# A bias as three bf16 rows, and four changes of order and shared passes, in a fused attention and feed-forward kernel on 8 cores

## The chip, the cores and the metric

The kernel runs on the 8 cores of one Trainium2 chip, each with its own share of the batch and no exchange between them. The metric is the device time of one execution in microseconds (us), that of the slowest core; lower is better. All times below are of this kind or come from one profiled execution.

## The reference, cut to what matters

Input `x` is 32 sequences of 32 rows with 256 features; each core takes 4 sequences, that is 128 rows. Everything is fp32. Cut to its structure:

```python
# layer 1: conditioned attention, 16 heads of 16
xn  = rms_norm(x, g_norm) * (1 + scale) + shift
q, k, v = split(xn @ W_qkv);  q, k = rms_norm(q, g_q), rms_norm(k, g_k)
o   = softmax(q k^T / 4) v;   o = o + o @ W_out
# layer 2: causal attention, 16 heads of 16, with biases
q, k, v = split(o @ w_qkv.T + b_qkv)
x   = x + softmax(q k^T / 4 + causal) v @ w_out.T + b_out
# layer 3: conditioned block, 16 heads of 128, feed-forward of 1024
y   = x + gate1 * (attention(ln(x) * (1 + scale1) + shift1) @ out_w + out_b)
y   = y + gate2 * (gelu((ln(y) * (1 + scale2) + shift2) @ ffn_w1 + b1) @ ffn_w2 + b2)
# layer 4: quantised feed-forward of 704
def bitlinear(x, w):
    xs = 127 / clip(max(abs(x), -1), 1e-5);  xq = clip(round(x * xs), -128, 127) / xs
    ws = 1 / clip(mean(abs(w)), 1e-5);       wq = clip(round(w * ws), -1, 1) / ws
    return xq @ wq.T
gate, up = split(bitlinear(rmsnorm(y) * norm_weight, w_gate_up))
out = x + bitlinear(relu(gate) ** 2 * up, w_down)
```

## The kernel before, in words

The 128 rows of a core are one tile, so there are no loops over data: the program is one long sequence for each engine, written by hand, tied together by named semaphores. SP issues the 27 loads in a fixed order at the start (`loads`, L206 to L244) and later one half of the result; ScalarE issues the other. In the order of the loads stand the small weights of layers 1 and 2 (with `b_v2`, the values' bias of layer 2, one row of 256), `rows` (biases spread over all partitions), and then the large ones: the four groups of `w_qkv` of layer 3 (1.5 MB each) with `wgu`, `w_out` and `wdn` between them, and the feed-forward weights.

TensorE's program (`@block.tensor`) sets the order of everything. `keep_warm(n, b)` (L330) puts n products of zeros with 512 columns each into a bank that isn't used then.

- Layer 1: sum of squares, scale and shift, keys, queries and values, then `scores(1)`, with the sums of the squared queries between its halves. ScalarE copies and squares the queries, fills the first of four blocks of `vblk` with values (`fill_values(1, 0, 1)`, L682), waits for TensorE's sums, makes the inverse root `qr` (L655, L657) and fills the other three blocks (L685). Then it does the exponentials (L693). The scores are multiplied by `qr` beside that, one half by GpSimd (L293), one by VectorE (L848), and VectorE transposes the probabilities (L853).
- Layer 2: the product with the values' bias (L454: a row of ones by the row `b_v2`, in fp32) opens the accumulation in `v_ps[1]`; then come `scores(2)` and the two fp32 products with the values' weights (L459), which close it (`v_made2`). ScalarE (between its two exponentials) and VectorE (L859) copy the values into `vblk`.
- GpSimd adds the output bias to x (L302), waits for `rows` and adds a bias to shift1 (L305), and does a few passes for later residuals.
- Layer 3: four groups g of four heads. For each, TensorE runs `project_qk(g)` (which first waits for the load of its group), `attend(g - 1)`, `project_v(g)`, `head_scores(g)` and `project_out(g - 1)`. ScalarE keeps keys and values, VectorE the queries (`keep_q`, L931), does the softmax (`soft_heads`) and keeps the attention's output (`keep_a`, L969). Between these, the weights of layer 4 are prepared: ScalarE sums their absolute values (`weight_size`, L719), TensorE spreads a sum to all partitions with a product of one or two columns (`sizes_spread(j)`, L568: j = 0 for `w_gate_up` ahead of group 2, j = 1 for `w_down` ahead of group 3), VectorE makes mean, inverse and step of it (`unit(j)`, L978 to L987) and rounds and caps the weights in three passes a piece (`quantise`, L996 to L1004).
- After group 3 comes the second layer norm: TensorE multiplies for gate2 (`ada(2, 2, 4)`), runs `keep_warm(6, 7)` and then the two transposes of L480; after them come the feed-forward products in eight column blocks (L597) and back (L615). The products of block m go to bank `HF_BANKS[m % 6]`.
- Layer 4: VectorE forms z in two halves of 128 columns (L1035, L1037, L1058). ScalarE squares and sums beside it (L776, L778) and takes a root (L781). VectorE reduces z to its largest size (L1063) and combines it with the root (L1067), inverts, scales and rounds to bf16 (L1069 to L1073). TensorE transposes, multiplies (`gu_ps`); ScalarE and VectorE form `hid` in two halves of 352 columns (L1093 to L1098); VectorE takes the maximum of each half (L1102), caps it (L1105), inverts it (L1107), and then, for columns 0 to 383 and 384 to 703, scales (L1112) and rounds (L1115) to bf16. TensorE transposes three blocks of each (L634), VectorE caps these (L1118), TensorE multiplies (L640), and L1123 adds x and gives the result.

Within each engine the instructions run in the order written. A read behind a write on the same engine has a wait on a semaphore too.

Of the kernel before, what the change touches and what calls it, by code (L numbers as in the profile page):

```python
# [14 lines left out]
ALU = mybir.AluOpType  # L15
# [22 lines left out]
NEG = -1e30  # L38
VW = HD + 1
# [30 lines left out]
def build(nc, a, out):  # L70
    with ExitStack() as ctx:
# [33 lines left out]
        eps5, eps6 = sb("eps5", [P, 1]), sb("eps6", [P, 1])  # L105
# [28 lines left out]

        K1, Q1, V1 = range(3)
# [17 lines left out]
        rg, hid = qkv2_room[:, 0:F], qkv2_room[:, F:2 * F]  # L153
# [31 lines left out]
        wsum_ps = bank(5, cols=3)  # L185
# [64 lines left out]
        def _(pool):  # L250
            G = nc.gpsimd

            G.memset(warm[:, :], 0.0).then_inc(sem("warm_set"), 1)  # L253
            G.memset(eps6[:, :], 1e-6).then_inc(sem("eps_set"), 1)
            G.memset(eps5[:, :], 1e-5).then_inc(sem("eps_set"), 1)
            G.memset(ones[:, :], 1.0).then_inc(sem("ones_set"), 1)
            pool.wait_ge(sem("ones_set"), 1)
# [3 lines left out]
            pool.wait_ge(sem("ones_set"), 1)  # L261
            G.affine_select(blk[:, :].rearrange("p (h d) -> p h d", d=HD), ones[:, :].rearrange("p (h d) -> p h d", d=HD),
                            pattern=[[-HD, P // HD], [0, HD]], compare_op=ALU.is_ge, fill=0.0, base=0, channel_multiplier=1
                            ).then_inc(sem("blk_lower"), 1)
            pool.wait_ge(sem("blk_lower"), 1)
# [15 lines left out]
            G.memset(causalb[:, :], 0.0).then_inc(sem("causal_zeroed"), 1)  # L281
            pool.wait_ge(sem("causal_zeroed"), 1)
# [39 lines left out]
        def _(pe):  # L322
# [12 lines left out]
            pe.wait_ge(sem("warm_set"), 1)  # L335
            keep_warm(7, 7)

            pe.wait_ge(sem("ones_set"), 1)
# [225 lines left out]
            def sizes_spread(j):  # L564
                pe.wait_ge(sem("wsum_made"), (2, 3)[j])
                pe.wait_ge(sem("vh_kept"), 2 + j)
                cols = (slice(0, 2), slice(2, 3))[j]
                mm(wsum_ps[:, cols], ones[:, :], wsum[:, cols], start=True, stop=True).then_inc(sem("wsum_spread"), 1)  # L568
# [6 lines left out]
            for g in range(1, NG):  # L575
                if g >= 2:
                    sizes_spread(g - 2)
# [11 lines left out]
            ada(2, 2, 4).then_inc(sem("mod_made_gate2"), 1)  # L589

# [12 lines left out]
            for m in range(KF):  # L603
                if HF_BANKS[m % 6] == 6:
# [12 lines left out]
            keep_warm(10, 7)  # L617
# [11 lines left out]
            keep_warm(13, 7)  # L629
# [15 lines left out]
        def _(act):  # L645
# [13 lines left out]
            act.wait_ge(sem("eps_set"), 2)  # L659
# [121 lines left out]
            f(q8[:, 0:1], q8[:, 0:1], ACT.Sqrt, bias=q8[:, 9:10], scale=1.0 / D).then_inc(sem("std3_made"), 1)  # L781
# [4 lines left out]
            f(rg[:, FH:F], rg[:, FH:F], ACT.Square).then_inc(sem("relu_squared"), 1)  # L786
            act.wait_ge(sem("result"), 2)
# [3 lines left out]
        def _(dve):  # L791
# [183 lines left out]
            def unit(j):  # L975
                dve.wait_ge(sem("wsum_spread"), j + 1)
                if j == 0:
                    mark("wgu_sum0", V.tensor_copy(wstat[:, 2:3], wsum_ps[:, 0:1]).then_inc(sem("vector_steps"), 1))  # L978
                    dve.wait_ge(sem("vector_steps"), at["wgu_sum0"])
                    mark("wgu_sum", V.tensor_tensor(wstat[:, 0:1], wsum_ps[:, 1:2], wstat[:, 2:3], ALU.add).then_inc(sem("vector_steps"), 1))  # L980
# [207 lines left out]
```

## Time and profile before

| what | value |
|---|---|
| median of 3 runs | 93.61 us (93.09 to 93.72) |
| the profiled execution | 92.63 us |
| its span, slowest core (core 5) | 90.7 us |
| spans of the 8 cores | 89.9 to 90.7 us |
| busy in the span | TensorE products 81.9 us, VectorE 57.2, ScalarE 33.2, GpSimd 16.5 |
| read from HBM | 18.52 MB |

The span runs from a core's first to its last instruction; the execution's time has 1.93 us more around it. Rows give start and length in us from the span's start, then engine, line and operation. PE is TensorE, PEld its weight loads, DVE VectorE, ACT ScalarE, POOL GpSimd. An fp32 product shows as two matmuls. "[0.33 <-ACT qT L711]" behind a row is idle time ahead of it and what ended it; in the chain, "issue" is time in which nothing that the profile shows was waited for.

### The profile page before, as it was taken

Reading aid. Unit: us, or ns where it says so; the run is one execution under the profiler, and the core shown is the slowest. Engines: PE = TensorE matmul, PEld = TensorE weight load, DVE = VectorE, ACT = ScalarE, POOL = GpSimd, SP = SyncE. Lnnn points to the kernel's source line nnn. Section 1 sums busy time; section 2 is a strip of 40 time slices with the busy share of each in tenths; the row PEclk is TensorE's granted clock in tenths of the full one; section 3 lists DMA queues with packets and bytes.
Section 4 is the critical chain, followed back from the end, with each engine's and each line's share of the span. In section 5 each row is a group of like instructions: output and inputs, shape, how many; then the busy total and the mean of one; then the engine's idle time right before and its main releaser. Section 6 shows DMA issues by size and latency. Waiting matters only on the chain.

```text
span 90.7 us, 2053 instructions; the slowest of 8 cores (89.9 to 90.7 us)
## 1 busy us (share of the span) xinstructions
PE 81.9 (90%) x807; PEld 63.5 (70%) x807; DVE 57.2 (63%) x157; ACT 33.2 (37%) x83; POOL 16.5 (18%) x43
## 2 busy tenths in 40 slices
PE   5999989889988899999999999999998999959670
PEld 1587868678856697697699769966883999525140
DVE  0675058613866743286287779998768963787970
ACT  5120558433430414359506540503007585306000
POOL 6686406802400032000000000000000740000000
PEclk9999999999999999999999999999999999999995
DMA  1989989999999999999999999930000000000002
GB/s 43 165 240 327 263 255 347 399 315 359 325 305 363 337 336 329 341 369 331 298 385 345 320 314 347 314 141 4 0 0 0 7 0 0 0 0 0 4 0 58
DMA packets 4043, 18.78 MB, mean 207 GB/s; under 512 B 577, under 2 KB 962, under 8 KB 2754
## 3 DMA queue, kind: packets, MB, share of 16 engines
q1 hardware_dynamic: 3890, 18.59, 63.3%
q8 instruction: 6, 0.10, 0.5%
q10 hardware_dynamic: 144, 0.07, 0.3%
q14 instruction: 3, 0.02, 0.1%
HBM read 18.52 MB, written 0.13 MB: 206 GB/s over the span
## 4 chain that ended last, share of the span: by engine, by line
PE 69%; DVE 17%; ACT 5%; issue 5%; DVEq 0%; POOL 0%; POOLq 0%
PE ps L327 30%; PE ps L548 6%; PE ps L333 5%; PE ps L597 4%; PE ps L615 4%; PE ps L537 3%; ACT vblk L668 3%; PE ps L502 2%; PE ps L527 2%; PE ps L417 2%; PE ps L399 2%; PE ps L557 1%; PE ps L474 1%; PE ps L355 1%; PE ps L459 1%
## 5 line engine op out<-in xcount | busy, mean ns | idle before, releaser
L327 PE MATMUL ps<-xmT,w_qkv_g 128*128 128x128 f32 x112 | 13.4, 278 | 0.0
L333 PE MATMUL ps<-warm 128*128 128x512 bf16 x41 | 12.0, 434 | 1.1 <-POOL warm L253 1.1
L327 PEld LDWEIGHTS ps<-xmT,w_qkv_g 128*128 128x128 f32 x112 | 12.8, 192 | 0.1
L333 PEld LDWEIGHTS ps<-warm 128*128 128x128 bf16 x41 | 4.3, 108 | 5.5 <-issue 1.4
L735 ACT ACTIVATE kh<-ps,pack 128x128 f32<-128x128 f32 x16 | 4.6, 368 | 9.2 <-PE ps L327 7.2
L327 PE MATMUL ps<-w_qkv_g,xmT 128*128 128x512 f32 x16 | 7.6, 599 | 0.0
L316 POOL TENSOR_TENSOR xc<-mod,rows 128x256 f32<-128x256 f32 x1 | 1.4, 1430 | 33.3 <-DVE mod L875 33.3
L327 PE MATMUL ps<-ada_w,cond_rep 128*128 128x256 f32 (+1 forms) x28 | 6.4, 357 | 0.0
L548 PE MATMUL ps<-w_out,aT 128*128 128x256 f32 x24 | 5.9, 388 | 0.0
L931 DVE TENSOR_TENSOR qh<-ps,pack 128x512 f32<-128x512 f32 x4 | 2.8, 690 | 4.3 <-PE ps L327 4.3
L548 PEld LDWEIGHTS ps<-w_out,aT 128*128 128x128 f32 x24 | 4.4, 190 | 1.0 <-issue 0.5
L960 DVE STREAM_TRANSPOSE hpT<-hpr 32x128 f32<-32x128 f32 x16 | 4.8, 303 | 0.3
L327 PEld LDWEIGHTS ps<-ada_w,cond_rep 128*128 128x128 f32 x28 | 4.6, 192 | 0.5
L742 ACT ACTIVATE vh<-ps 128x512 f32<-128x512 f32 x4 | 2.4, 597 | 5.4 <-PE ps L327 5.4
L537 PE MATMUL ps<-hpT,vh 128*128 128x128 f32 x32 | 4.2, 275 | 0.0
L327 PEld LDWEIGHTS ps<-w_qkv_g,xmT 128*128 128x128 f32 x16 | 2.7, 190 | 2.0 <-issue 1.9
L655 ACT ACTIVATE rstd<-mv,eps 128x1 f32<-128x1 f32 x2 | 0.6, 295 | 9.4 <-DVE mv L901 9.4
L537 PEld LDWEIGHTS ps<-hpT,vh 128*128 128x128 f32 x32 | 4.0, 192 | 0.1
L597 PE MATMUL ps<-xmT,w_ff 128*128 128x128 f32 x32 | 3.8, 277 | 0.2 <-DVE xmT L913 0.2
L597 PEld LDWEIGHTS ps<-xmT,w_ff 128*128 128x128 f32 x32 | 3.6, 192 | 0.4 <-issue 0.4
L615 PE MATMUL ps<-w_ff,w_qkv 128*128 128x128 f32 x32 | 3.7, 275 | 0.0
L615 PEld LDWEIGHTS ps<-w_ff,w_qkv 128*128 128x128 f32 x32 | 3.7, 192 | 0.0
(190 smaller groups left out, 156.0 us busy)
## 6 DMA issues: line engine op xcount, KB each, us to landing
w_qkv_g<-in_w_qkv SPq DMA_DIRECT2D x4, 1536.0 KB, 28.2
w_out<-in_w_out SPq DMA_DIRECT2D x2, 1024.0 KB, 33.1
w_ff<-in_w_ff SPq DMA_DIRECT2D x2, 1024.0 KB, 39.9
ada_w<-in_ada_w SPq DMA_DIRECT2D x3, 512.0 KB, 11.1
wgu<-in_w_gate_up SPq DMA_DIRECT2D x1, 1408.0 KB, 26.8
rows<-in_rows SPq DMA_DIRECT2D x1, 1152.0 KB, 14.0
wdn<-in_w_down SPq DMA_DIRECT2D x1, 768.0 KB, 34.1
w_emb<-in_w_emb SPq DMA_DIRECT2D x2, 256.0 KB, 3.6
```

The lines of the kernel that those rows point to most:

```text
L327: last = mm(dst, w, m, start=(k == 0), stop=(k == len(pairs) - 1))
L333: mm(ps[:, b, :], warm[:, :], warm[:, :].unsqueeze(1).broadcast_to([P, 4, P]), start=True, stop=True)
L399: last = mm(sc_ps[seq, g, k * 2 * T:(k + 1) * 2 * T], qT[pair, k, seq], kT2[pair, k, b, :, :].rearrange("p r t -> p (r t)"), start=(l == 1 ...
L537: last = mm(aT_by(g, h), vh[g % 2][:, h * DH:(h + 1) * DH], hpT[:, h, :], start=True, stop=True)
L548: last = mm(y3_ps, aT[g % 2][:, h, :], w_out[:, n, :], start=(n == 0), stop=(n == H - HG - 1))
L597: return mm(hf_ps[m], w_ff1[:, k, m * P:(m + 1) * P], xmT[:, k, :], start=(k == 0), stop=(k == KD - 1))
L615: last = mm(y4_ps[c], hT[:, m, :], w_ff2[:, m, COLS[c]], start=(m == 0), stop=(m == KF - 1))
L668: f(vblk[l - 1][seq, :, b, 0:HD], heads(v_ps[l - 1][seq, :]), ACT.Copy).then_inc(sem(f"vblk_made{l}"), 1)
L735: last = f(kh[g % 2][:, h, :], kh_ps[g % 2][:, h * N:(h + 1) * N], ACT.Identity, bias=qkv_b[:, n:n + 1])
L742: f(vh[g % 2][:, :], vh_ps, ACT.Copy).then_inc(sem("vh_kept"), 1)
L931: V.tensor_tensor(qh[g % 2][:, :, :], qh_ps[g % 2].rearrange("p (h n) -> p h n", n=N), qkv_b[:, g * HG:(g + 1) * HG].unsqueeze(2).broadcas ...
L960: last = V.transpose(hpT[seq, :, seq], hpr[seq, :, :])
```

## The change

1. Values' bias of layer 2. GpSimd splits the row `b_v2` into three bf16 rows that sum to it exactly: round to bf16, subtract, round the rest, subtract, round. This takes one memset, three copies and two subtractions on one partition, after the bias of x and ahead of the wait for `rows`. The rows lie in room of `kh0` and `xm` that isn't used then. TensorE opens the accumulation with the first fp32 product of the values ahead of the scores, and adds three bf16 products and the second fp32 product after them.
2. Order in layer 1: ScalarE fills two blocks of `vblk` instead of one ahead of `qr`.
3. Size of `w_down`: `sizes_spread(1)` goes from the head of group 3 to behind gate2's product, into bank 3; `unit(1)` goes behind gate2's bias. TensorE waits for it ahead of feed-forward block 3, the first in bank 3, and no longer ahead of group 3's values.
4. Maximum of z: each half is reduced right after it is made, and one pass takes the larger of both and of the root. The factor 1e-5 moves into the root's scale and bias and into the step of the weights.
5. Hidden values: one reduction over 705 columns (704 and the cap, which is kept as column 704) instead of two over 352; the division by 127 becomes a pass behind it, in the place of the cap's. Scaling and the first half of the rounding are one pass; for columns 384 to 703 ScalarE does it.
6. `keep_warm(10, 7)` and `keep_warm(13, 7)` become 9 and 12; some semaphores of constants are merged, and one memset of a column `round_to` is added.

```diff
+LEAST = 1e-5
...
+        b_room = kh[0][0:1, :, :].rearrange("p h n -> p (h n)").bitcast(BF16)
+        b_parts, ones_row, b_rest = b_room[:, 0:3 * D].rearrange("p (j n) -> p j n", j=3), b_room[:, 3 * D:3 * D + P], xm[0:1, :]
...
-        rg, hid = qkv2_room[:, 0:F], qkv2_room[:, F:2 * F]
+        rg, hid = qkv2_room[:, 0:F], qkv2_room[:, F:2 * F + 1]
...
-        wsum_ps = bank(5, cols=3)
+        wsum_ps = [bank(5, cols=2), bank(3, cols=1)]
...
+            G.memset(round_to[:, :], ROUND).then_inc(sem("consts_set"), 1)
...
+            G.memset(ones_row, 1.0).then_inc(sem("b_parts_made"), 1)
+            loaded(pool, "in_b_v2")
+            for j in range(3):
+                rest = b_rest if j else b_v2[0:1, :]
+                if j:
+                    pool.wait_ge(sem("b_parts_made"), 2 * j + 1)
+                G.tensor_copy(b_parts[:, j, :], rest).then_inc(sem("b_parts_made"), 1)
+                if j < 2:
+                    pool.wait_ge(sem("b_parts_made"), 2 * j + 2)
+                    G.tensor_tensor(b_rest, rest, b_parts[:, j, :], ALU.subtract).then_inc(sem("b_parts_made"), 1)
             loaded(pool, "in_rows")
...
-            loaded(pe, "in_b_v2")
             pe.wait_ge(sem("shift1_raw"), 1)
-            mm(v_ps[1], ones[0:1, :], b_v2[0:1, :], start=True, stop=False)
+            mm(v_ps[1], o2T[:, 0, :], w_qkv2[:, V1, 0, :], start=True, stop=False)
...
             scores(2)
-            for k in range(KD):
-                last = mm(v_ps[1], o2T[:, k, :], w_qkv2[:, V1, k, :], start=False, stop=(k == KD - 1))
-            last.then_inc(sem("v_made2"), 1)
+            pe.wait_ge(sem("b_parts_made"), 6)
+            for j in range(3):
+                mm(v_ps[1], ones_row, b_parts[:, j, :], start=False, stop=False)
+            mm(v_ps[1], o2T[:, 1, :], w_qkv2[:, V1, 1, :], start=False, stop=True).then_inc(sem("v_made2"), 1)
...
-                if g >= 2:
-                    pe.wait_ge(sem("wmean_made"), g - 1)
+                if g == 2:
+                    pe.wait_ge(sem("wmean_made"), 1)
...
-                if g >= 2:
-                    sizes_spread(g - 2)
+                if g == 2:
+                    sizes_spread(0)
...
             ada(2, 2, 4).then_inc(sem("mod_made_gate2"), 1)
+            sizes_spread(1)
...
+                if HF_BANKS[m % 6] == 3:
+                    pe.wait_ge(sem("wmean_made"), 2)
...
-            keep_warm(10, 7)
+            keep_warm(9, 7)
...
-            keep_warm(13, 7)
+            keep_warm(12, 7)
...
-            fill_values(1, 0, 1)
+            fill_values(1, 0, 2)
...
-            fill_values(1, 1, B)
+            fill_values(1, 2, B)
...
-            f(q8[:, 0:1], q8[:, 0:1], ACT.Sqrt, bias=q8[:, 9:10], scale=1.0 / D).then_inc(sem("std3_made"), 1)
+            f(q8[:, 0:1], q8[:, 0:1], ACT.Sqrt, bias=q8[:, 9:10], scale=LEAST ** 2 / D).then_inc(sem("std3_made"), 1)
...
+            act.wait_ge(sem("hinv_made"), 1)
+            f(hid[:, HB * P:F], hid[:, HB * P:F], ACT.Identity, bias=round_to[:, :], scale=q8[:, 3:4]).then_inc(sem("h_scaled1"), 1)
...
-                if g >= 2:
-                    unit(g - 2)
                 if g == 2:
+                    unit(0)
                     quantise(0, 0)
...
             keep_mod(slice(2 * ADA + D, 3 * ADA), gate2_ps, "_gate2")
+            unit(1)
             for step in range(3):
                 quantise(2, step)
...
+                dve.wait_ge(sem("vector_steps"), at["z_made"])
+                mark("zmax_made", V.tensor_reduce(hmax2[:, c:c + 1], z[:, COLS[c]], AX.X, ALU.max, apply_absolute_value=True).then_inc(sem("vector_steps"), 1))
...
-            dve.wait_ge(sem("vector_steps"), at["z_made"])
-            mark("zmax_made", V.tensor_reduce(col[S_ZMAX], z[:, :], AX.X, ALU.max, apply_absolute_value=True).then_inc(sem("vector_steps"), 1))
...
-            mark("xmax_made", V.tensor_scalar(col[S_MAX], col[S_STD], 1e-5, col[S_ZMAX], ALU.mult, ALU.max).then_inc(sem("vector_steps"), 1))
+            mark("xmax_made", V.tensor_scalar(col[S_MAX], hmax2[:, 0:1], hmax2[:, 1:2], col[S_STD], ALU.max, ALU.max).then_inc(sem("vector_steps"), 1))
...
-            for j in range(2):
-                half = slice(j * FH, (j + 1) * FH)
-                dve.wait_ge(sem("vector_steps"), at[f"hid_made{j}"])
-                mark(f"hmax_made{j}", V.tensor_reduce(hmax2[:, j:j + 1], hid[:, half], AX.X, ALU.max, apply_absolute_value=True).then_inc(sem("vector_steps"), 1))
-            dve.wait_ge(sem("vector_steps"), at["hmax_made1"])
+            dve.wait_ge(sem("vector_steps"), at["hid_made0"])
+            dve.wait_ge(sem("vector_steps"), at["hid_made1"])
             dve.wait_ge(sem("vector_steps"), at["least_made"])
-            mark("hcap_made", V.tensor_scalar(col[S_MAX], hmax2[:, 0:1], hmax2[:, 1:2], col[S_LEAST], ALU.max, ALU.max).then_inc(sem("vector_steps"), 1))
+            mark("hmax_made", V.tensor_reduce(hmax2[:, 0:1], hid[:, 0:F + 1], AX.X, ALU.max, apply_absolute_value=True).then_inc(sem("vector_steps"), 1))
+            dve.wait_ge(sem("vector_steps"), at["hmax_made"])
+            mark("hpart_made", V.tensor_scalar(col[S_MAX], hmax2[:, 0:1], 1.0 / 127.0, None, ALU.mult).then_inc(sem("vector_steps"), 1))
...
-                mark(f"h_scaled{j}", V.tensor_scalar(hid[:, first:end], hid[:, first:end], col[S_INV], 127.0, ALU.mult, ALU.mult
-                                                     ).then_inc(sem("vector_steps"), 1))
-                dve.wait_ge(sem("vector_steps"), at[f"h_scaled{j}"])
-                V.tensor_scalar(hq[:, first:end], hid[:, first:end], ROUND, ROUND, ALU.add, ALU.subtract).then_inc(sem("hq_made"), 1)
+                if j == 0:
+                    mark("h_scaled0", V.tensor_scalar(hid[:, first:end], hid[:, first:end], col[S_INV], ROUND, ALU.mult, ALU.add
+                                                      ).then_inc(sem("vector_steps"), 1))
+                    dve.wait_ge(sem("vector_steps"), at["h_scaled0"])
+                else:
+                    dve.wait_ge(sem("h_scaled1"), 1)
+                V.tensor_scalar(hq[:, first:end], hid[:, first:end], ROUND, None, ALU.subtract).then_inc(sem("hq_made"), 1)
```

## Rows read from the trace of the kernel before

**Rows 1.** The page: shares of the chain that ended last, by engine, core 5.
```profile
PE 69%; DVE 17%; ACT 5%; issue 5%; DVEq 0%; POOL 0%; POOLq 0%
```
**Rows 2.** The chain of waits of core 0: start, length, what.
```profile
13.20 33.05 DMA w_qkv_g<-in_w_qkv
```
**Rows 3.** The timeline of SP, core 5: the issue of the third group.
```profile
12.82 1.22 SPq L244 DMA_DIRECT2D w_qkv_g<-in_w_qkv  x1
```
**Rows 4.** DMA issues of 12.2 to 13.9 us, core 5: size, us from issue to landing.
```profile
w_qkv_g<-in_w_qkv SPq DMA_DIRECT2D x1, 1536.0 KB, 33.5
```
**Rows 5.** The chain of waits of core 5, at the third and fourth group.
```profile
46.27 0.12 PE ps L568 x2
46.38 3.79 PE ps L327 x32
...
55.09 0.12 PE ps L568 x2
...
59.78 0.14 issue
```
**Rows 6.** The timeline of core 5, 13 to 16 us: layer 1.
```profile
13.73 0.27 ACT L655 ACTIVATE qr<-ps,eps 128x16 f32<-128x16 f32 x1 [1.00 <-PE ps L373]
...
14.28 1.21 ACT L668 ACTIVATE vblk<-ps 32x256 f32<-32x256 f32 x3
...
15.20 0.50 DVE L848 TENSOR_TENSOR sc<-sc,qr 128x256 f32<-128x256 f32 x1
15.52 0.72 ACT L693 ACTIVATE pr<-sc 128x256 f32<-128x256 f32 x2
```
**Rows 7.** The timeline of core 5, 21 to 24 us: layer 2.
```profile
21.49 0.69 PE L454 MATMUL ps<-b_v,ones 1*128 1x256 f32 x2
...
23.06 1.13 PE L459 MATMUL ps<-w_qkv,o2T 128*128 128x256 f32 x4
...
23.76 0.42 ACT L693 ACTIVATE pr<-sc 128x256 f32<-128x256 f32 x1 [1.80 <-DVE sc L842]
```
**Rows 8.** The timeline of GpSimd, core 5.
```profile
16.47 1.21 POOL L302 TENSOR_SCALAR pack<-pack 128x128 f32<-128x128 f32 x2
...
22.21 0.72 POOL L305 TENSOR_TENSOR mod<-mod,rows 128x256 f32<-128x256 f32 x1 [4.53 <-DMA rows<-in_rows]
```
**Rows 9.** Groups of GpSimd by line and form, core 5: busy us, mean ns.
```profile
L316 POOL TENSOR_TENSOR xc<-mod,rows 128x256 f32<-128x256 f32 x1 | 1.4, 1430 | 33.3 <-DVE mod L875 33.3
```
**Rows 10.** The timeline of VectorE at the fourth group, core 5.
```profile
56.38 0.16 DVE L984 TENSOR_SCALAR wstat<-ps 128x1 f32<-128x1 f32 x1
...
59.13 0.68 DVE L931 TENSOR_TENSOR qh<-ps,pack 128x512 f32<-128x512 f32 x1
```
**Rows 11.** The timeline of TensorE at the second layer norm, core 5.
```profile
69.41 0.59 PE L480 MATMUL ps<-ident,xmod 128*128 128x128 f32 x2 [0.16 <-DVE xmod L908]
```
**Rows 12.** The timeline of core 5, 78 to 80 us: maximum of z.
```profile
78.61 0.42 DVE L1063 TENSOR_REDUCE q<-w_emb 128x1 f32<-128x256 f32 x1
78.72 0.29 ACT L781 ACTIVATE q<-q 128x1 f32<-128x1 f32 x1
79.12 0.21 DVE L1067 TENSOR_SCALAR q<-q 128x1 f32<-128x1 f32 x1
```
**Rows 13.** The timeline of core 5, 83 to 88 us: hidden values.
```profile
83.69 0.94 DVE L1102 TENSOR_REDUCE hmax<-w_qkv 128x1 f32<-128x352 f32 x2
84.67 0.27 DVE L1105 TENSOR_SCALAR q<-hmax,q 128x1 f32<-128x1 f32 x1
...
85.91 0.38 DVE L1112 TENSOR_SCALAR w_qkv<-w_qkv,q 128x320 f32<-128x320 f32 x1
...
86.32 0.33 DVE L1115 TENSOR_SCALAR w_qkv_g<-w_qkv 128x320 bf16<-128x320 f32 x1
86.56 0.35 DVE L1118 TENSOR_SCALAR w_qkv_g<-ps 128x384 bf16<-128x384 bf16 x1
...
87.49 0.34 PEld L640 LDWEIGHTS ps<-w_qkv_g 128*128 128x128 bf16 x6 [0.19 <-DVE w_qkv_g L1118]
```
**Rows 14.** Busy time by stretch, core 5: PE, PEld, DVE, ACT, POOL, clock.
```profile
85.20:86.10 0.90, 0.03 (x1) 0.00 (x0) 0.86 (x3) 0.00 (x0) 0.00 (x0) 1.00 0.02 9
```

More of the change, by code:

```diff
@@ L38 @@
 NEG = -1e30
+LEAST = 1e-5
+WARM_SET, EPS_SET, ONES_SET, ROUND_SET = 1, 3, 4, 5
 VW = HD + 1
@@ L104, in build @@
         warm = sb("warm", [P, P], BF16)
-        eps5, eps6 = sb("eps5", [P, 1]), sb("eps6", [P, 1])
+        eps5, eps6, round_to = sb("eps5", [P, 1]), sb("eps6", [P, 1]), sb("round_to", [P, 1])
         ident = sb("ident", [P, P])
@@ L251, in _ @@
             G = nc.gpsimd
[L253 to L257, printed above, removed]
+            G.memset(warm[:, :], 0.0).then_inc(sem("consts_set"), 1)
+            G.memset(eps6[:, :], 1e-6).then_inc(sem("consts_set"), 1)
+            G.memset(eps5[:, :], 1e-5).then_inc(sem("consts_set"), 1)
+            G.memset(ones[:, :], 1.0).then_inc(sem("consts_set"), 1)
+            G.memset(round_to[:, :], ROUND).then_inc(sem("consts_set"), 1)
+            pool.wait_ge(sem("consts_set"), ONES_SET)
             G.affine_select(ident[:, :], ones[:, :], pattern=[[-1, P]], compare_op=ALU.is_equal, fill=0.0,
                             base=0, channel_multiplier=1).then_inc(sem("ident_made"), 1)
-            pool.wait_ge(sem("ones_set"), 1)
+            pool.wait_ge(sem("consts_set"), ONES_SET)
             G.affine_select(blk[:, :].rearrange("p (h d) -> p h d", d=HD), ones[:, :].rearrange("p (h d) -> p h d", d=HD),
                             pattern=[[-HD, P // HD], [0, HD]], compare_op=ALU.is_ge, fill=0.0, base=0, channel_multiplier=1
-                            ).then_inc(sem("blk_lower"), 1)
-            pool.wait_ge(sem("blk_lower"), 1)
+                            ).then_inc(sem("draft_made"), 1)
+            pool.wait_ge(sem("draft_made"), 1)
             G.affine_select(blk[:, :].rearrange("p (h d) -> p h d", d=HD), blk[:, :].rearrange("p (h d) -> p h d", d=HD),
@@ L280, in _ @@
                     pool.wait_ge(sem("vblk_set"), l * B + b + 1)
-            G.memset(causalb[:, :], 0.0).then_inc(sem("causal_zeroed"), 1)
-            pool.wait_ge(sem("causal_zeroed"), 1)
+            G.memset(causalb[:, :], 0.0).then_inc(sem("draft_made"), 1)
+            pool.wait_ge(sem("draft_made"), 2)
             for b in range(B):
@@ L333, in keep_warm @@
                     mm(ps[:, b, :], warm[:, :], warm[:, :].unsqueeze(1).broadcast_to([P, 4, P]), start=True, stop=True)
-            pe.wait_ge(sem("warm_set"), 1)
+            pe.wait_ge(sem("consts_set"), WARM_SET)
             keep_warm(7, 7)
-            pe.wait_ge(sem("ones_set"), 1)
+            pe.wait_ge(sem("consts_set"), ONES_SET)
             pe.wait_ge(sem("xsq_made"), 1)
@@ L565, in sizes_spread @@
                 pe.wait_ge(sem("wsum_made"), (2, 3)[j])
-                pe.wait_ge(sem("vh_kept"), 2 + j)
+                if j == 0:
+                    pe.wait_ge(sem("vh_kept"), 2)
+                else:
+                    pe.wait_ge(sem("qh_kept"), NG)
                 cols = (slice(0, 2), slice(2, 3))[j]
-                mm(wsum_ps[:, cols], ones[:, :], wsum[:, cols], start=True, stop=True).then_inc(sem("wsum_spread"), 1)
+                mm(wsum_ps[j], ones[:, :], wsum[:, cols], start=True, stop=True).then_inc(sem("wsum_spread"), 1)
             feature_major(1)
@@ L657, in inverse_root @@
                 f(dst, dst, ACT.Exp, scale=-0.5).then_inc(sem(made), 1)
-            act.wait_ge(sem("eps_set"), 2)
+            act.wait_ge(sem("consts_set"), EPS_SET)
             loaded(act, "in_pack1")
@@ L1115, in _ @@
-                V.tensor_scalar(hq[:, first:end], hid[:, first:end], ROUND, ROUND, ALU.add, ALU.subtract).then_inc(sem("hq_made"), 1)
+                if j == 0:
+                    mark("h_scaled0", V.tensor_scalar(hid[:, first:end], hid[:, first:end], col[S_INV], ROUND, ALU.mult, ALU.add
+                                                      ).then_inc(sem("vector_steps"), 1))
+                    dve.wait_ge(sem("vector_steps"), at["h_scaled0"])
+                else:
+                    dve.wait_ge(sem("h_scaled1"), 1)
```

21 lines of the change are left out of this document (11 added, 10 removed).

## The prediction

> **What bounds the kernel now.** I read the chain of waits of the slowest core (core 5) first: TensorE holds 69% of it, VectorE 17%, ScalarE 5%, and no transfer stands among its shares [rows 1]. So one would expect that whatever shortens TensorE's path, or the short VectorE and ScalarE links between its stretches, shortens the kernel. The chain of another core warns against that. On core 0 it runs back from 46.25 us into the load of the third group of `w_qkv`: issued at 13.20, it landed 33.05 us later [rows 2]. On core 5 the same load was issued at 12.82 [rows 3] and took 33.5 us [rows 4], so it landed at about 46.32, while TensorE's projection of that group began at 46.38, behind the tiny product of L568 [rows 5]. The chain shows no wait there only because TensorE arrived 0.06 us after the data. This load is issued by SP long before, in a fixed order that the change doesn't touch. Everything that is saved before 46 us is therefore worth at most 0.06 us on core 5 and nothing on core 0; what is saved behind it counts in full, as no load stands in the chain after that.
>
> **The change part by part.** All times are of the profiled execution: 92.63 us, a span of 90.7 and 1.93 around it. The median of the runs shown is 93.61, and I carry the difference over to it. I go in order of time.
>
> Order of value fills (L682, L685). Before its logarithm at 13.73 ScalarE sat idle for 1.00 us, waiting for TensorE's sums; behind it came three fills of 1.21 us together (0.40 each), and then the exponentials at 15.52 [rows 6]. One fill moves up into the idle time, where it costs nothing (0.60 us stay). The exponentials could start 0.40 earlier; the first one's transpose on VectorE then finds the scaling pass of L848 in front, which runs from 15.20 to 15.70 [rows 6] and after which the transpose could start at 15.72 where it now starts at about 15.95. I take 0.25 us, bounds 0 and 0.40.
>
> Bias of the values. Before: a one-row fp32 product of 0.69 us at 21.49 ahead of the scores, then two fp32 products, 1.13 us, from 23.06 [rows 7]. After: one of the fp32 products (0.56) stands ahead of the scores, so they start 0 to 0.13 earlier; I take 0.06. Behind the scores stand three bf16 products with 256 columns and one fp32 product. The bf16 ones I price from both sides: at nothing as the lower end, at an fp32 product's 0.56 each as the upper; bf16 takes fewer passes per column, and I take 0.10 each, 0.86 in all, 0.27 less than before. That gains nothing: the values were complete at 24.19, and ScalarE, their reader, was in its exponential until 24.18 [rows 7]. At the upper end the values would come 1.1 us later and the path would lose that.
> The rows are made by GpSimd: a memset, three copies and two subtractions on one partition with 256 elements, behind the bias of x that ends at 16.47 + 1.21 = 17.68. Its next task waits 4.53 us for a load and starts at 22.21 [rows 8]. A two-input pass over 256 elements took 0.72 there; the same form took 1.43 while VectorE was busy with large passes [rows 9]. One partition or 128 makes no difference that I count on. With 0.15 for the memset and 0.72 for each of five passes the rows are ready at 17.68 + 0.15 + 3.60 = 21.43, ahead of the 22.8 at which TensorE asks for them and of the 22.21 at which GpSimd's next task could begin; with 1.43 each it is 24.98 and late (a rival below). Their load has been issued at the start. So it is hidden.
> All this together would bring TensorE to the third group 0.31 earlier. The load lets 0.06 through.
>
> Size of `w_down` (sizes_spread(1), unit(1)). It leaves the fourth group's head. TensorE loses 0.12 us at 55.09 [rows 5]. VectorE loses three passes from 56.38 to 56.78 [rows 10] in front of its quantising passes; these held up its copy of the queries, 59.13 to 59.81 [rows 10], for which TensorE then stood 0.14 us at 59.78 [rows 5]. With VectorE 0.40 earlier the copy waits for TensorE alone, so the stall goes too. After that the chain is TensorE's again. Gain 0.25 us, bounds 0.12 and 0.26.
> The tiny product comes back ahead of six filler products before the second layer norm's transposes, where TensorE had stood idle 0.16 us [rows 11]; it takes 0.12 of that. I count 0.03 lost, bounds 0 and 0.12. The three VectorE passes come back under the feed-forward products, where VectorE had some 2 us to spare; TensorE's new wait for them falls at its fourth column block, about 1.4 us into the products, and the pass it waits for is done about 0.6 into them. Nothing.
>
> Maximum of z by halves. The reduction of 256 elements ran from 78.61 to 79.03; a half costs some 0.30, so it would end at 78.91. But the next pass waits for ScalarE's root too, and that ended at 79.01 [rows 12]: 0.02 to 0.03 is what is gained. The pass behind it, 0.21 with one column operand [rows 12], now has two, like the one of L1105 with 0.27 [rows 13]. Sum +0.03, bounds -0.12 and +0.06.
>
> Maximum of the hidden values in one pass. The two of L1102 took 0.94 us together from 83.69, and the first began before the pass ahead of it had ended, at 83.78 [rows 13], because it doesn't read it. From 256 elements in 0.42 [rows 12] and 352 in 0.52 (half of the two passes and their overlap) comes 1.04 ns per element, so 705 take 0.89; it has to wait for 83.78 and some 0.05 of waits, and ends at 84.72, where it was 84.63. Behind it L1105's 0.27 [rows 13] becomes a pass with constants, 0.16 like L984's [rows 10]. Sum -0.02.
> The Trainium skill ("VectorE: DVE Perf Modes", section "The DRAIN you can't avoid") says that an operation does not start until the pipeline is empty after the one before, and the page's formula for such a pass, (N+151)/0.96 ns, would give an estimate of 1.05 us for two and 0.89 for one: 0.16 saved. The rows disagree for passes that don't depend on each other (0.94 for both, begun before their predecessor's end); by the page the sum of this part would be -0.18. It is the lower bound; the upper is +0.10.
>
> Second half scaled by ScalarE. VectorE drops its pass from 85.91 (0.38) and does the rounding, which stood at 86.32 with 0.33 [rows 13], right behind the first half's: 86.65 becomes about 86.27. ScalarE's pass over 320 elements, beside VectorE's 0.82 us of work on the first half, is about 0.47 (0.42 for 256 [rows 7]) and hidden. The cap of the first half, at 86.56 behind the rounding [rows 13], needs its transposes, which are done about 86.5: it moves 0.06 only. The cap of the second half follows it directly and is done at about 87.15 instead of 87.44, and TensorE's last six products, whose weights came at 87.49 [rows 13], follow their predecessors at about 87.22. Gain 0.27, bounds 0 and 0.38.
>
> Fewer fillers (10 to 9, 13 to 12): TensorE was waiting behind both. Nothing, if the clock stays.
>
> Sum: -0.06 - 0.25 + 0.03 + 0.03 - 0.02 - 0.27 = -0.54 us. The profiled execution would take 92.1, and the median 93.61 - 0.54, **93.1 us**.
>
> **Rivals.**
> The load doesn't bind. If in most executions the third group lands some tenths earlier against TensorE, all 0.31 of the first part passes through: -0.79, 92.8 us. For it: core 5's chain shows no wait. Against: core 0's does [rows 2], and core 5's margin is 0.06.
> The tail gives nothing: ScalarE's pass or the first half's cap takes the place of the dropped pass, and the hidden maximum comes out at +0.10. Then -0.54 + 0.27 + 0.12 = -0.15, 93.5 us. For it: the first cap moves only 0.06, and everything of TensorE is queued behind it. Against: the second cap had waited for transposes that now come earlier.
> GpSimd late. This one ends slower. If its passes cost 1.43 each, the rows are ready at 24.98, the values 0.86 later at 25.84 instead of 24.19, and the second small layer ends about 1.4 us later; as the load gives no slack, 93.61 - 0.48 + 1.4 = 94.5 us. It decides from 24.19 - 0.86 = 23.3 on, that is 1.1 us per pass. For it: one row of this length. Against: that row lay beside large VectorE passes, and between 17.7 and 21.5 VectorE is nearly idle.
> The clock falls. With one filler less, TensorE's idle time before the last transposes grows from 0.9 to about 1.1 us. In the stretch before them it was busy 0.03 of 0.9 us with a granted clock of 1.00 [rows 14], the upper of the two levels. If it went to the lower (1.2 GHz), the last transposes and twelve products, about 1.1 us on the path, would take up to twice that: 93.1 + 1.1 = 94.2 us.
> The Trainium skill ("TensorE: Matmul & The Clock Gate", section "What's actually happening") says that the slow level is the default and that activity alone holds the fast one. By that rule, removing fillers is the wrong direction; the row shows that 0.9 us of idleness was borne.
>
> **How the numbers follow.** The forecast has 0.63, the load that doesn't bind 0.18, the tail without gain 0.12, GpSimd late 0.04, the clock 0.03. A measurement here tells about 1% from no change, 0.94 us. Faster by that needs 92.67: half of the second case, when the tail's terms also come out at their far ends (0.09), and 0.05 of the forecast's own spread: 0.14. Slower by that comes from the last two cases, 0.07. Within 1%: 0.79. The range reaches from 92.5 (everything passes and the tail's terms are good) to 93.9 (the tail gives nothing and the bf16 products or GpSimd cost some tenths); what it leaves out is the two slow cases and the farthest of the fast one.
>
> **What would show it.** Right: the third group's projection still begins at about 46.3 on the slowest core, now with a wait for the load in front of it, although the exponentials of the first small layer start 0.2 to 0.4 earlier; no stall ahead of the fourth group's scores; the last rounding ends 0.4 after the one before. GpSimd's five passes lie between 17.7 and 22. Wrong: a wait of TensorE for GpSimd behind the second scores, a granted clock under 1.00 before 88 us, or a third group that starts clearly under 46.

## The result, and the profile after

The changed kernel takes 92.6 us (median of 22 runs, beside 93.57 us for the kernel before in 22 runs on the same chips). The ratio, which is not simply the quotient of the two medians, is 0.992, with a 95% interval of 0.9895 to 0.9945: 0.75 us less, between 0.52 and 0.98. The forecast was 0.54 less, just inside that interval. The gain is under 1%. For four of the experiments below (e5 to e8) the chip gave both kernels a lower clock on one die; their times decide nothing, and only stages that ran at full clock are used of them.

The profiled execution of the changed kernel took 92.49 us, its slowest core (core 2) has a span of 90.8. It looks like no gain at all beside 92.63 and 90.7. The chain of waits of core 2 says why it is not a fair pair (start, length, what):

```profile
12.76 34.28 DMA w_qkv_g<-in_w_qkv
47.04 0.04 issue
47.09 3.84 PE ps L342 x32
...
55.85 3.57 PE ps L342 x32
59.42 0.89 PE ps L552 x8
60.31 0.45 PE ps L542 x29
...
68.35 0.12 PE ps L586 x2
68.46 1.32 PE ps L348 x6
69.78 0.03 issue
69.81 0.34 PE ps L495
```

This core began late: the first pass on layer 1's keys (L852) started at 12.38 us, where it stood at 11.63 on the slowest core before, since the first small loads land at different times on each core and in each execution (10.6 to 12.6 us for this pass over the cores of the profiled executions outside e5 to e8, two cores later still). And it then stood before the third group's load, which landed at 47.04. Behind these two accidents the program is stiff: in each kernel the stages below have the same length, within 0.03 us, on nearly every core that runs at full clock. So I compare lengths of stages, read off the timeline, and not positions:

| stage, from the start of one to the start of the next | before | after | forecast change | measured |
|---|---|---|---|---|
| layer 1 keys (L828, L852) to first group's products (L502, L517) | 20.06 | 19.86 | -0.31 | -0.20 |
| first group to third group (L327, L342), least of all cores | 14.56 | 14.56 | 0, and +0.25 of wait for the load | 0; +0.20 of wait on the slowest core |
| third group to gating of y3 (L1026, L1049) | 17.71 | 17.34 | -0.25 | -0.37 |
| to the feed-forward (L597, L616) | 6.16 | 6.16 | +0.03 | 0 |
| to layer 4's products | 10.85 | 10.91 | +0.03 | +0.06 |
| to the inverse of the hidden maximum (L1107, L1130) | 3.91 | 3.91 | -0.02 | 0 |
| to the first result pass (L1123, L1149) | 2.97 | 2.72 | -0.27 | -0.25 |

Without the wait for the load the stages add up to -0.76 us, and the many runs say -0.75. Their interval is too wide to say what the load takes: with 0.20 us of wait taken off, the stages would give -0.56, which it takes in as well. For the profiled pair the account closes too: +0.75 for the late start, +0.20 for the longer wait for the load (14.84 us on this core against 14.64), -0.74 for the other stages: 87.95 + 0.21 = 88.16, the place of L1149.

**Layer 1.** ScalarE in the changed kernel (timeline of core 2):

```profile
13.11 0.79 ACT L689 ACTIVATE vblk<-ps 32x256 f32<-32x256 f32 x2
14.49 0.27 ACT L676 ACTIVATE qr<-ps,eps 128x16 f32<-128x16 f32 x1 [0.58 <-PE ps L388]
14.79 0.22 ACT L678 ACTIVATE qr<-qr 128x16 f32<-128x16 f32 x1
15.03 0.80 ACT L689 ACTIVATE vblk<-ps 32x256 f32<-32x256 f32 x2
15.85 0.42 ACT L714 ACTIVATE pr<-sc 128x256 f32<-128x256 f32 x1
16.49 0.42 ACT L714 ACTIVATE pr<-sc 128x256 f32<-128x256 f32 x1 [0.23 <-DVE sc L872]
```

Both fills fit ahead of `qr`; its idle time shrank from 1.00 [rows 6] to 0.58, and the first exponential starts 1.36 us after the logarithm at 14.49; before it was 1.79. But in front of the second exponential there is a new wait of 0.23 us, for VectorE's scaling pass L872. That wait took the place of the fill: counted from the keys' pass (11.63 and 12.38), the first exponential starts 0.42 us earlier than before, the second only 0.10, which is the gain that the fills turn out to bring (e7 below).

**Layer 2.** TensorE and GpSimd, same core:

```profile
22.05 0.60 PE L468 MATMUL ps<-w_qkv,o2T 128*128 128x256 f32 x2
22.67 1.01 PE L414 MATMUL ps<-kT,qT 32*32 32x64 f32 x64
23.62 0.49 PE L474 MATMUL ps<-kh 1*128 1x256 bf16 x3
24.04 0.70 PE L475 MATMUL ps<-w_qkv,o2T 128*128 128x256 f32 x2
```

```profile
18.52 0.39 POOL L314 CAST kh<-b_v 1x256 bf16<-1x256 f32 x1
18.99 0.66 POOL L317 TENSOR_TENSOR xm<-b_v,kh 1x256 f32<-1x256 f32 x1
...
20.91 0.39 POOL L314 CAST kh<-xm 1x256 bf16<-1x256 f32 x1
22.76 0.73 POOL L320 TENSOR_TENSOR mod<-mod,rows 128x256 f32<-128x256 f32 x1 [1.46 <-DMA rows<-in_rows]
```

The product ahead of the scores is 0.09 shorter than the bias product was [rows 7], so the scores start that much earlier. Behind the scores nothing is won: three bf16 products hold TensorE from 23.62 to 24.04, 0.14 each, and the values are complete at 24.74, 1.12 after 23.62, where it was 1.13 [rows 7]. GpSimd has the rows ready at 21.30, 2.3 us before TensorE asks, and still waits 1.46 for `rows` afterwards.

**Maximum of z, hidden maximum, last rounding** (timeline of core 2):

```profile
79.01 0.29 DVE L1084 TENSOR_REDUCE hmax<-w_emb 128x1 f32<-128x128 f32 x1
79.12 0.29 ACT L802 ACTIVATE q<-q 128x1 f32<-128x1 f32 x1
79.52 0.27 DVE L1091 TENSOR_SCALAR q<-hmax,q 128x1 f32<-128x1 f32 x1 [0.22 <-ACT q L802]
...
84.33 0.89 DVE L1126 TENSOR_REDUCE hmax<-w_qkv 128x1 f32<-128x705 f32 x1
...
85.69 0.65 ACT L810 ACTIVATE w_qkv<-w_qkv,round_to,q 128x320 f32<-128x320 f32 x1 [2.08 <-DVE q L1130]
86.09 0.62 DVE L1141 TENSOR_SCALAR w_qkv_g<-w_qkv 128x384 bf16<-128x384 f32 x2
...
86.59 0.51 PE L655 MATMUL ps<-identb,w_qkv_g 128*128 128x128 bf16 x6 [1.12 <-DVE w_qkv_g L1141]
86.96 0.62 DVE L1144 TENSOR_SCALAR w_qkv_g<-ps 128x384 bf16<-128x384 bf16 x2 [0.25 <-PE ps L655]
87.37 0.67 PEld L661 LDWEIGHTS ps<-w_qkv_g 128*128 128x128 bf16 x12 [0.44 <-DVE w_qkv_g L1144]
```

VectorE's half of z is reduced at 79.30 and then waits 0.22 us for ScalarE's root; the pass behind it has grown from 0.21 [rows 12] to 0.27, and that is the whole of the +0.06. ScalarE's scaling of the second half (0.65 us) ends at 86.34; VectorE's second rounding starts at about 86.38. The six transposes and the twelve last products now run without a break between their halves, and the chain goes through the first half: VectorE waits 0.25 for its transposes at 86.96.

### The profile page after: what moved, and what is told of

Same layout as the page of the kernel before. It is cut to its first block, busy times and chain, and to the rows that moved or that the text cites. A ratio compares the mean times of both kernels' runs of the same rounds, so it can differ in the third digit from the quotient of the medians.

```text
span 90.8 us, 2057 instructions; the slowest of 8 cores (89.6 to 90.8 us)
## 1 busy us (share of the span) xinstructions
PE 81.4 (90%) x806; PEld 62.8 (69%) x806; DVE 56.8 (63%) x156; ACT 34.0 (37%) x84; POOL 18.4 (20%) x50
## 4 chain that ended last, share of the span: by engine, by line
DMA 38%; PE 35%; SPq 12%; DVE 8%; issue 3%; ACT 1%; DVEq 0%
DMA w_qkv_g<-in_w_qkv 38%; PE ps L342 14%; SPq L248 12%; PE ps L616 4%; PE ps L563 4%; PE ps L636 4%; PE ps L572 2%; PE ps L552 2%; PE ps L348 1%; DVE hmax L1126 1%; PE ps L542 1%; PE ps L661 1%; DVE w_qkv L1122 1%; DVE w_qkv L1117 1%; DVE w_qkv L1119 1%
## 5 line engine op out<-in xcount | busy, mean ns | idle before, releaser
L342 PE MATMUL ps<-xmT,w_qkv_g 128*128 128x128 f32 x112 | 13.4, 277 | 0.1
L342 PEld LDWEIGHTS ps<-xmT,w_qkv_g 128*128 128x128 f32 x112 | 12.9, 192 | 0.3 <-DMA w_qkv_g<-in_w_qkv 0.2
L348 PE MATMUL ps<-warm 128*128 128x512 bf16 x39 | 11.5, 437 | 1.1 <-POOL eps L259 1.1
L342 PE MATMUL ps<-w_qkv_g,xmT 128*128 128x512 f32 x16 | 7.6, 599 | 0.0
L331 POOL TENSOR_TENSOR xc<-mod,rows 128x256 f32<-128x256 f32 x1 | 0.7, 722 | 33.2 <-DVE mod L899 33.2
L342 PE MATMUL ps<-ada_w,cond_rep 128*128 128x256 f32 (+1 forms) x28 | 6.4, 357 | 0.0
L342 PEld LDWEIGHTS ps<-ada_w,cond_rep 128*128 128x128 f32 x28 | 4.6, 193 | 0.5
L342 PEld LDWEIGHTS ps<-w_qkv_g,xmT 128*128 128x128 f32 x16 | 2.7, 190 | 2.0 <-issue 1.9
L616 PE MATMUL ps<-xmT,w_ff 128*128 128x128 f32 x32 | 3.8, 277 | 0.2 <-DVE xmT L937 0.2
L616 PEld LDWEIGHTS ps<-xmT,w_ff 128*128 128x128 f32 x32 | 3.6, 192 | 0.4 <-issue 0.4
```

Of the source, the lines that this page charges most:

```text
L342: last = mm(dst, w, m, start=(k == 0), stop=(k == len(pairs) - 1))
L348: mm(ps[:, b, :], warm[:, :], warm[:, :].unsqueeze(1).broadcast_to([P, 4, P]), start=True, stop=True)
L616: return mm(hf_ps[m], w_ff1[:, k, m * P:(m + 1) * P], xmT[:, k, :], start=(k == 0), stop=(k == KD - 1))
```

## Experiments

The first three make one group of parts each on the kernel before.

**e1_early: the bias rows and the order of fills alone.** (The diff is that of parts 1 and 2 of the change.)

> Only parts 1 and 2 of the change (bias as three bf16 rows, two fills ahead of qr). Theory A, the load of the third group binds: TensorE is ready for that group 0.2 us earlier than before, but on the cores whose load lands at 46 us or later it waits 0.2 to 0.4 us in front of it, and the time changes by 0 to -0.1 us (ratio 0.999 to 1.000). Rival B, the load doesn't bind: -0.2 to -0.3 us (ratio 0.997), and no wait for the load on the slowest core. In the stage itself: the fp32 and three bf16 products behind the second scores take as long as the two fp32 products did (1.07 us, within 0.03), so all of the 0.2 us comes from the fill and from the earlier start of the scores.

Ratio 1.0007, interval 0.9973 to 1.0042: it decides nothing between 0 and 0.2 us. The stage does: 19.86 us on all eight cores, 20.06 before. The slowest core (core 3) had no wait for the load, 14.56 us from first to third group; the two that had one (cores 5 and 6, 0.26 and 0.53 us over 14.56) had begun early and reached the first result pass 0.4 and 0.5 us before it. This is against my theory A. Here the load held up cores that were early anyway, but it is one execution.

**e2_size: the size of `w_down` alone.** (Part 3's diff.)

> Only part 3 (the size of w_down moved behind gate2's product). Both the chain's 0.12 us of the tiny product and the 0.14 us stall ahead of the fourth group's scores go: from the start of the third group's projection to the gating of y3, 17.67 us before, it should take 17.35. The tiny product ahead of the second layer norm costs 0 to 0.03. Time -0.3 us (ratio 0.997). Rival: the stall stays and only the 0.12 goes, -0.1 us.

Stage 17.33 to 17.34 us on seven cores (17.36 on the eighth), 17.71 before, and 6.17 behind it against 6.16. Ratio 0.9999 (0.9969 to 1.0028), which just takes in the -0.3 us expected, and not quite the -0.37 of the stage.

**e3_tail: parts 4 to 6 alone.**

> Only parts 4 to 6 (maxima, ScalarE's half, one filler less each, merged semaphores of the constants). From the end of the inverse to the first result pass 2.53 us instead of 2.78; z's part +0.06, the hidden maximum 0 within 0.03. Time -0.2 us (ratio 0.998). Rival, everything of the tail comes out as nothing: the stretch from gating y4 to the result as long as before, ratio 1.000.

Stages 10.91, 3.91 and 2.72 against 10.85, 3.91 and 2.97: -0.19 us in all. Ratio 1.0021 (0.9993 to 1.005). The interval doesn't take in the 0.998 to which the stages add. In the profiled execution the first keys' weights of the slowest core (core 5) took 7.67 us to land; it began its first group at 33.08, a microsecond and more after all others. Such starts differ from run to run.

The times of the three don't add up to that of the change: +0.07, -0.01 and +0.20 us, where the stages say -0.20, -0.37 and -0.19. These are times of the slowest core. The mean of the eight cores' spans, over the same runs, is steadier and did fall in each: by 0.11 us (give or take 0.13 at 95%), 0.27 (0.13) and 0.12 (0.09), together 0.50 (0.25); for the whole change it fell by 0.71 (0.18, e9 below). So the parts do make the cores faster. That the slowest core of each run didn't follow because of late starts, which 12 runs don't level, is argued, not shown.

**e11_tiny_back: what the tiny product costs.** The stage of the third group gained 0.37, not the 0.25 forecast. VectorE's stall was 0.14; so the product should be worth 0.23, though the chain gave it 0.12 [rows 5]. An unread product in its old place, with VectorE's passes left away, tells:

```diff
                 if g == 2:
                     sizes_spread(0)
+                if g == 3:
+                    pe.wait_ge(sem("wsum_made"), 3)
+                    pe.wait_ge(sem("vh_kept"), 3)
+                    mm(ps[:, 5, 2:3], ones[:, :], wsum[:, 2:3], start=True, stop=True)
```

> The changed kernel with one more product of one column, whose result nobody reads, at the head of group 3, where the size of w_down was spread before; VectorE's passes stay away. From the third group to the gating of y3, now 17.33 us, before 17.71: if the product costs TensorE the 0.12 us that the chain showed, 17.45; if it costs 0.23, since its two weight loads (0.19 us each) stand uncovered, 17.56.

17.56 us on cores 0, 1 and 7, 17.58 on the others, which had waited for the load; without the product such cores show 17.34 and 17.36. So it costs 0.22 us, and the chain books half of that on the products that follow. The products around it show why one column isn't cheap: an fp32 product shows as two matmuls, the matmuls with 128 columns follow each other every 0.11 us (3.57 us for 32), and twice 0.11 is 0.22. The product costs what one with 128 columns costs. That the weight loads (0.19 us each) set this pace is argued, not shown. Timeline of TensorE, its slowest core:

```profile
56.10 0.28 PE L599 MATMUL ps<-wsum,ones 128*128 128x1 f32 x2
56.24 3.82 PE L342 MATMUL ps<-xmT,w_qkv_g 128*128 128x128 f32 x32
```

In the chain of e2_size, without the product, the same 32 take 3.57 us; before they took 3.68. The first line is of e2_size, the second of the kernel before, core 5:

```profile
55.33 3.57 PE ps L327 x32
55.21 3.68 PE ps L327 x32
```

**e7_no_bias and e8_no_fill: which of the two brought the 0.20 us.** e7 is the changed kernel with the fp32 bias product back, e8 with `fill_values(1, 0, 1)` and `fill_values(1, 1, B)` back.

> The changed kernel with the fp32 bias product back at its old place. From the keys' pass of layer 1 to the first group's projection (now 19.86 us, before 20.06): if the fill alone brought the 0.20, 19.86; if the earlier start of the scores brought a part, 19.90 to 19.92. GpSimd's six passes are gone, and nothing waits less for it.

> The changed kernel with one fill ahead of qr, as before. From the keys' pass of layer 1 to the first group's projection: 20.06 if the bias brought nothing, 20.00 to 20.02 if it brought a part; together with the run without the bias rows the two parts should add up to 0.20.

The stage (which ran at full clock on every core) takes 19.95 to 19.97 us in both, on all cores. Each part brings 0.10. Both expectations had the bias at 0.04 to 0.06 at most; it is as large as the fill. In e7, with the fills alone, ScalarE's second exponential has the new wait too (core 4):

```profile
15.61 0.42 ACT L702 ACTIVATE pr<-sc 128x256 f32<-128x256 f32 x1 [0.23 <-DVE sc L860]
```

**e12_late_rows: GpSimd's room.** Eight more copies ahead of the split:

```diff
             loaded(pool, "in_b_v2")
+            for n in range(8):
+                G.tensor_copy(b_rest, b_v2[0:1, :]).then_inc(sem("delay"), 1)
+                pool.wait_ge(sem("delay"), n + 1)
```

> The changed kernel with eight more copies of the bias row on GpSimd ahead of the split (8 x 0.43 = 3.4 us). The rows were ready 2.3 us before TensorE asked for them (21.3 against 23.6), so TensorE should now wait 1.1 us for them behind the second scores, and the way from the keys' pass to the first group should be 0.9 to 1.1 us longer than 19.86. If GpSimd had no such room in hand, 3.4 longer.

The eight copies took 3.55 us, and TensorE waited 1.29 us for the rows; on cores 4 and 5 the stage grew by 1.29, to 21.15. The difference, 2.26 us, is the room of 2.3 as expected; the wait is above the 1.1 forecast, as the copies took more than 3.4 us. Core 3 didn't wait at all: its second layer ran late for another reason (21.43). But on the five other cores, where TensorE waited 0.98 to 1.30, the stage grew by 2.3 to 2.6, which the expectation hadn't. Timeline of TensorE on core 7, and busy time by stretch (PE, PEld, DVE, ACT, POOL, then granted clock, DMA share, GB/s) on cores 4 and 7:

```profile
24.07 0.50 PE L477 MATMUL ps<-kh 1*128 1x256 bf16 x3 [1.29 <-POOL kh L317]
24.50 1.12 PE L478 MATMUL ps<-w_qkv,o2T 128*128 128x256 f32 x2
```

```profile
24.00:26.00 2.00, 1.42 (x10) 1.14 (x11) 1.25 (x4) 0.60 (x2) 1.94 (x4) 1.00 1.00 344
26.00:28.00 2.00, 1.72 (x39) 1.17 (x37) 0.62 (x2) 1.20 (x4) 0.05 (x1) 1.00 1.06 334
```

```profile
22.70:24.00 1.30, 0.08 (x5) 0.00 (x0) 1.23 (x4) 0.42 (x1) 1.16 (x4) 1.00 1.11 343
24.00:26.00 2.00, 1.93 (x8) 1.53 (x9) 0.86 (x3) 0.35 (x2) 1.54 (x3) 0.66 1.01 350
26.00:28.00 2.00, 2.00 (x7) 1.26 (x5) 0.53 (x2) 1.11 (x4) 0.00 (x0) 0.50 0.97 328
```

After the same wait core 4 went on at 1.00, and core 7 was on the lower of the two levels (0.50, that is 1.2 GHz) from about 24.6 to 28 us; L478's two matmuls took 1.12 us there and 0.70 on core 4. Cores 0, 1, 2 and 6 show the lower level too, beginning between 0.3 and 1.4 us after the wait's end; core 3, without a wait, doesn't, and in no other run did a core leave 1.00 in this stage. Why cores 4 and 5 were spared is open.

**e4_split, e5_before_split, e9_after_again: does the load bind?** The third group's load in two, queries' and keys' weights first:

```diff
-            ("in_w_qkv_g2", w_qkv[2][:, :, :, :], a["w_qkv"][2]),
+            ("in_w_qkv_g2", w_qkv[2][:, :, 0:2, :], a["w_qkv"][2][:, :, 0:2, :]),
+            ("in_w_v_g2", w_qkv[2][:, :, 2:3, :], a["w_qkv"][2][:, :, 2:3, :]),
...
+                if g == 2:
+                    loaded(pe, "in_w_v_g2")
                 accumulate(vh_ps, [(xmT[:, k, :], w_qkv[g][:, k, 2, :]) for k in range(KD)]).then_inc(sem("vh_made"), 1)
```

> The changed kernel, with the third group's load split: queries' and keys' weights (1 MB) at its old place, the values' (0.5 MB) as a load of its own right behind. Theory A: the projection of group 3 has its data 1.3 to 1.6 us earlier, no core waits for it, all cores begin it when TensorE is ready (45.6 to 46.3 us, now up to 47.1), and the time falls by 0.3 to 0.6 us against the changed kernel: ratio to the kernel before 0.986 to 0.989. Rival B, the load doesn't bind: as the changed kernel, 0.992. Rival C: the extra issue on SP pushes later loads back and another group waits: over 0.992.

The two loads, on its slowest core (size, us from issue to landing):

```profile
w_qkv_g<-in_w_qkv SPq DMA_DIRECT2D x1, 1024.0 KB, 32.3
w_qkv_g<-in_w_qkv SPq DMA_DIRECT2D x1, 512.0 KB, 33.9
```

No core waits: 14.55 to 14.56 us from first to third group on all eight. Ratio 0.990 (0.9866 to 0.9934): its point lies between what A and B expected, and the interval takes in both. The same edit on the kernel before:

> The kernel before, with only the third group's load split (queries' and keys' weights, then the values'). Theory A, as the four runs so far suggest it: the load holds up only cores that started early, so on the slowest core it costs 0 to 0.1 us in most executions. All eight cores show 14.56 us from the first group's projection to the third's (now 14.56 to 15.06), and the time falls by 0 to 0.2 us (ratio 0.998 to 1.000). Rival B, what the prediction said (the load binds on the slowest core): -0.3 us or more (ratio 0.996 or less).

97.08 us beside 97.0 for the kernel before; on the two cores at full clock to the third group (4 and 5) that stage took 14.56. Inconclusive. The changed kernel once more, beside the next one:

> The changed kernel once more, beside the next one on the same chip. By stages: 19.86 us from the keys' pass of layer 1 to the first group, 14.56 and more to the third (more where the load is waited for), 17.33 to the gating of y3, 10.91 from the feed-forward to layer 4. Sum of what the stages save against before, without the load's wait: 0.20 + 0.38 - 0.06 + 0.24 = 0.76 us, ratio 0.992.

Ratio 0.9894 (0.9848 to 0.9941), the stages as in the table. Its slowest core (core 3) waited again, 14.82 us instead of 14.56:

```profile
13.78 32.98 DMA w_qkv_g<-in_w_qkv
46.77 0.04 issue
46.81 3.28 PE ps L342 x27
```

Over the profiled executions the slowest core lost to this load 0.08 us (before), 0.28 and 0.26 (changed kernel, two executions), and nothing in e1, e2, e3 and e11. So it is neither free nor a bound in every execution, as the prediction made it.

**e6_best and e10_best_again: split load, z in one piece.** The changed kernel with e4's edit and without part 4: the reduction over 256 columns, the factor 1e-5 in L1067 and the unscaled root are back.

> The changed kernel with the split load and without part 4 (z reduced in one piece again, root and step unscaled). From the feed-forward's first product to the first of layer 4: 10.85 us again instead of 10.91, all else as in the run of the split kernel. Ratio to the kernel before 0.989 to 0.991; it should be at or just under that of the split kernel. Rival: the halves did save something and it goes, over 10.91.

> The changed kernel with the third group's load split and z reduced in one piece again, on this chip. 14.56 us between first and third group on all eight cores, 10.85 from the feed-forward to layer 4. If the load seldom holds up the slowest core (theory A): 0.06 to 0.2 us under the changed kernel. If it binds it in most executions (theory B): 0.3 us or more under it.

In both, 10.85 us from the feed-forward to layer 4's products, the 0.06 are back (in e6 on cores 4 to 7). e6 took 96.4 us beside 97.0. e10 has a ratio of 0.9855 (0.9805 to 0.9906), 14.55 to 14.56 us to the third group on all eight cores, and its slowest core's chain passes the third group without a load:

```profile
44.71 1.92 PE ps L566 x8
46.63 0.12 PE ps L589 x2
46.75 3.34 PE ps L343 x29
```

Against e9 on the same chip it is 0.4% less, some 0.36 us, with intervals that overlap; 0.06 of it is z, and up to 0.26 the load. The mean of the eight cores' spans is sharper: 0.27 us less than in e9, give or take 0.15, so some 0.2 of it is the load (an estimate: 0.27 less the 0.06 of z). It is the fastest kernel of this study.

## Why the prediction came out as it did

The time and its direction were right: 0.54 us less forecast, 0.75 measured, inside the range. The measured value lies nearer to the rival in which the load doesn't bind (-0.79). Part of the agreement, with either, is luck: the fills were put 0.15 us too high, and the size of `w_down` 0.12 and the bias 0.04 too low. Term by term:

- **"The load lets 0.06 through": wrong as a rule, right in some executions.** It took one execution's distance between data and TensorE on one core for a property of the kernel. The landing of the unsplit load lies between 44.6 and 47.2 us over cores and executions (without e5 to e8 and e12), and the start of layer 1 differs by 2.5. Whether the core that ends last has a wait depends on both. In the two executions of the changed kernel it lost 0.28 and 0.26 us, that is 0.20 and 0.18 more than the 0.08 before, and nearly nothing of the 0.20 saved passed; e1's slowest core had no wait, and all of it passed; nor had that of e11, the changed kernel with a tiny product more behind this point. The mean of the cores' spans in e1, 0.11 less (give or take 0.13), can't decide between them.
- **Fills, 0.25 forecast, 0.10 measured (e7).** The direction was right and the next wait was named for the first half only. The second half's exponential waits 0.23 us for VectorE's scaling pass of its half, starts only 0.10 earlier than before, and TensorE needs both halves.
- **Bias, 0.06 forecast, 0.10 measured (e8).** The product ahead of the scores was 0.09 shorter, where 0.06 had been taken. Behind the scores 0.27 was forecast to be saved and to be worth nothing; in fact 0.01 is saved. A bf16 product cost 0.14 and not 0.10, and the fp32 product that stands alone 0.70 and not 0.56.
- **GpSimd hidden: right.** Ready at 21.30 on a core that ran 0.75 us later than the one of the forecast, which said 21.43: passes of 0.39 and 0.66 for the 0.72 assumed. e12 shows the rival's mechanism and the room that it would have had to use up: 3.55 us of delay cost a wait of 1.29.
- **Size of `w_down`, 0.25 forecast, 0.37 measured.** The stall of 0.14 went as said; the product was mis-sized, 0.22 and not 0.12 (e11): the prediction read its cost at its own row of the chain, and half of it stands in the rows behind. Its return ahead of the second layer norm cost nothing: the fillers there end at 69.78, just as the transposes can begin.
- **z by halves, +0.03 forecast, +0.06 measured.** The root was indeed what the reduction hid behind; not even the 0.03 of gain counted for it came. e10 takes the loss back.
- **Hidden maximum, -0.02 forecast, 0 measured.** One reduction took 0.89, as worked out. The Trainium skill's rule ("VectorE: DVE Perf Modes", section "The DRAIN you can't avoid"), which would have given -0.18 here, is not borne out for these passes: the two that it replaces had overlapped [rows 13]. In the same section the Trainium skill makes the exception that an operation which isn't held starts earlier.
- **Last rounding, -0.27 forecast, -0.25 measured.** ScalarE's pass was 0.65 and not 0.47; it ends 0.04 us before VectorE's second rounding starts, so it is hidden, but the rows show no room beyond that.
- **Clock.** TensorE's idle time ahead of the last transposes became 1.12 us, and the clock stayed at 1.00. That the rival was no fancy is shown by e12, where five cores fell to the lower level after 1.0 to 1.3 us of waiting in another place.

## What to carry to other kernels

When one profile shows a transfer landing just before its reader, look at that distance on all cores and in several executions before you call it the bound: the time is that of the core that ends last, and here that core waited for the load in some executions and had begun too late to wait in others. Where stages repeat to a hundredth of a microsecond, their lengths tell parts of a change apart that 12 timed runs can't. For every wait that you shorten, name what each consumer waits for next, the second half's as well as the first's; and price a product with one column like its neighbours with 128, and not by its own row in the chain.

## What the runs showed of the hardware that was not expected

- An fp32 product with one column between fp32 products with 128 costs 0.22 us of TensorE, as much as one of them (twice 0.11). The chain shows 0.12 of it at the product and 0.11 in the longer time of those behind it (3.68 against 3.57).
- After a wait of 1.0 to 1.3 us TensorE's granted clock fell to the lower level on five of the seven cores that had it, while two kept the upper one; on core 7 the stage grew by 2.61 us, twice its wait. The Trainium skill ("TensorE: Matmul & The Clock Gate", section "What's actually happening") says that the slow level is the default and that activity releases it; the five cores agree with that, and the two show that such a wait doesn't always cost the level.
- ScalarE's Identity with a column as scale and another as bias took 0.65 us for 320 elements, its Square without them 0.50 for 352.
